# GIN's 256-channel products stored by the input phases and loaded by the middle phases

## The diff under test

The input phases copy each 256-channel product from PSUM to a tile `wide_sb` on ScalarE, take the statistics from that tile, and store it (512 KB per group) in place of `z`. The middle phases load it (512 KB per group) and have no product with `W1`; ScalarE reads the loaded tile. The copies of the window's tiles (`level`) move from ScalarE to GpSimd in the three input phases. The same edits as below in `gin_in` are made in `gin_next`.

```diff
 def gin_in(...)
+        u, wide_sb = sb("u", [P, 2, W]), sb("wide_sb", [P, RING, 2, W])
+        @block.gpsimd
+        def _(pool):
+            paced(pool, level_in(pool, mybir.EngineType.Pool, nc.gpsimd.tensor_copy, level_passed), ring=RING)
...
             def back(i, g, slot):
-                wait(sp, u_down, g + 1, passed_sp)
-                sp.dma_start(block_of(z_cols, g), u_t[:, slot, :]).then_inc(stored[slot], 16)
-            paced(sp, (back, -1), window_in(sp), (front, 4), ring=RING)
+                wait(sp, wide_down, 2 * g + 2, passed_sp)
+                sp.dma_start(block_of(wide_cols, g), wide_sb[:, slot, :, :].rearrange("p h f -> p (h f)")).then_inc(stored[slot], 16)
+            paced(sp, (back, -2), window_in(sp), (front, 4), ring=RING)
...
-                    wait(v, wide, 2 * g + h + 1)
-                    group_stats(nc, stats, h, g, wide_ps[slot % 2][h][:, :], last).then_inc(counted, 1)
-            paced(v, (front, 1), choose_in(v), (back, 0), ring=RING)
+                    wait(v, wide_down, 2 * g + h + 1)
+                    group_stats(nc, stats, h, g, wide_sb[:, slot, h, :], last).then_inc(counted, 1)
+            paced(v, (front, 1), choose_in(v), (back, -1), ring=RING)
...
+            def wide_out(i, g, slot):
                 wait(act, stored[slot], 16 * i)
+                wait(act, counted, 2 * (g - RING + 1))
+                for h in range(2):
+                    wait(act, wide, 2 * g + h + 1)
+                    nc.scalar.copy(wide_sb[:, slot, h, :], wide_ps[slot % 2][h][:, :]).then_inc(wide_down, 1)
-            paced(act, level_in(act, mybir.EngineType.Activation, nc.scalar.copy), (turn_down, 1), down_in(act), ring=RING)
+            paced(act, (wide_out, -1), (turn_down, 1), down_in(act), ring=RING)
...
-                wait(pe, counted, 2 * (g - 1))
+                wait(pe, wide_down, 2 * (g - 1))
 def gin_middle(...)
-                wait(sp, wide, 2 * (g - RING + 1), passed_sp)
-                sp.dma_start(z_t[:, slot, :], block_of(z_cols, g)).then_inc(came[slot], 16)
+                wait(sp, wide_down, 2 * (g - RING + 1), passed_sp)
+                sp.dma_start(wide_in[:, slot, :, :].rearrange("p h f -> p (h f)"), block_of(wide_cols, g)).then_inc(came[slot], 16)
...
+                wait(act, came[slot], 16 * (i + 1))
                 wait(act, product, g - 1)
                 for h in range(2):
-                    wait(act, wide, 2 * g + h + 1)
-                    nc.scalar.activation(wide_sb[:, par, h, :], wide_ps[par][h][:, :], ACT.Relu, bias=affine[:, h, 1:2],
+                    nc.scalar.activation(wide_sb[:, par, h, :], wide_in[:, slot, h, :], ACT.Relu, bias=affine[:, h, 1:2],
                                          scale=affine[:, h, 0:1]).then_inc(wide_down, 1)
...
-            def front(i, g, slot):
-                par = slot % 2
-                wait(pe, came[slot], 16 * (i + 1))
-                wait(pe, wide_down, 2 * (g - 1))
-                for h in range(2):
-                    nc.tensor.matmul(wide_ps[par][h][:, :], m["gin1"][:, layer, h * P:(h + 1) * P], z_t[:, slot, :],
-                                     start=True, stop=True).then_inc(wide, 1)
...
-            paced(pe, (front, 1), *([(turn, -2)] if y_rows is not None else []), (back, 0), ring=RING)
+            paced(pe, *([(turn, -2)] if y_rows is not None else []), (back, 0), ring=RING)
 def program(...)
+    wide_cols = scratch("wide_cols", [G, P, 2 * W])
```

More of the change, by code:

```diff
@@ L1957, in group_stats, with gin_in @@
     return nc.vector.bn_stats(stats[:, h, ds(g * 6, 6)], product)
-def gin_in(nc, k, m, layer, h_rows, sums, z_cols, stats):
+def gin_in(nc, k, m, layer, h_rows, sums, wide_cols, stats):
     with nc.cleanup_on_exit(), ExitStack() as ctx:
@@ L1965, in gin_in @@
         h_in, u_t = (sb(n, [P, RING, W]) for n in ("h_in", "u_t"))
-        u = sb("u", [P, 2, W])
+        u, wide_sb = sb("u", [P, 2, W]), sb("wide_sb", [P, RING, 2, W])
         came, stored = ([sem(f"{n}{r}") for r in range(RING)] for n in ("came", "stored"))
-        u_made, u_turned, u_down, wide, counted, passed_sp = (sem(n) for n in (
-            "u_made", "u_turned", "u_down", "wide", "counted", "passed_sp"))
+        u_made, u_turned, u_down, wide, wide_down, counted, passed_sp = (sem(n) for n in (
+            "u_made", "u_turned", "u_down", "wide", "wide_down", "counted", "passed_sp"))
         spread_ps, spreads, window_in, level_in, choose_in, turn_in, down_in, spread_in = spread_sums(nc, k, ph, "r", sums, u_made, 1, banks=1)
@@ L1972, in gin_in @@
         wide_ps = [[ps(f"wide{n}{h}", [P, 512]) for h in range(2)] for n in range(2)]
+        level_passed = sem("level_passed")
         block = ctx.enter_context(nc.Block())
+        @block.gpsimd
+        def _(pool):
+            paced(pool, level_in(pool, mybir.EngineType.Pool, nc.gpsimd.tensor_copy, level_passed), ring=RING)
         @block.sync
@@ L2009, in turn_down @@
                 wait(act, wide, 2 * (g - RING + 1))
+                nc.scalar.copy(u_t[:, slot, :], u_ps[:, :]).then_inc(u_down, 1)
+            def wide_out(i, g, slot):
                 wait(act, stored[slot], 16 * i)
-                nc.scalar.copy(u_t[:, slot, :], u_ps[:, :]).then_inc(u_down, 1)
-            paced(act, level_in(act, mybir.EngineType.Activation, nc.scalar.copy), (turn_down, 1), down_in(act), ring=RING)
+                wait(act, counted, 2 * (g - RING + 1))
[3 more added lines that the diff above has]
+            paced(act, (wide_out, -1), (turn_down, 1), down_in(act), ring=RING)
         @block.tensor
@@ L2029, in _, with gin_next @@
             paced(pe, (back, 0), (front, 1), spread_in(pe), turn_in(pe), ring=RING)
-def gin_next(nc, k, m, layer, affine, y_cols, sums, z_cols, stats):
+def gin_next(nc, k, m, layer, affine, y_cols, sums, wide_cols, stats):
     with nc.cleanup_on_exit(), ExitStack() as ctx:
@@ L2039, in gin_next @@
         y_in, u_t = (sb(n, [P, RING, W]) for n in ("y_in", "u_t"))
-        h_t = sb("h_t", [P, 2, W])
+        h_t, wide_sb = sb("h_t", [P, 2, W]), sb("wide_sb", [P, RING, 2, W])
         came, stored = ([sem(f"{n}{r}") for r in range(RING)] for n in ("came", "stored"))
-        h_made, u_made, wide, counted, passed_sp = (sem(n) for n in ("h_made", "u_made", "wide", "counted", "passed_sp"))
+        h_made, u_made, wide, wide_down, counted, passed_sp = (sem(n) for n in ("h_made", "u_made", "wide", "wide_down", "counted", "passed_sp"))
         spread_ps, spreads, window_in, level_in, choose_in, turn_in, down_in, spread_in = spread_sums(
@@ L2054, in back @@
             def back(i, g, slot):
-                wait(sp, u_made, g + 1, passed_sp)
-                sp.dma_start(block_of(z_cols, g), u_t[:, slot, :]).then_inc(stored[slot], 16)
-            paced(sp, (back, 0), window_in(sp), (front, 5), ring=RING)
+                wait(sp, wide_down, 2 * g + 2, passed_sp)
+                sp.dma_start(block_of(wide_cols, g), wide_sb[:, slot, :, :].rearrange("p h f -> p (h f)")).then_inc(stored[slot], 16)
+            paced(sp, (back, -2), window_in(sp), (front, 5), ring=RING)
             for slot in range(RING):
@@ L2067, in hidden, with wide_out @@
                                      scale=affine[:, 0, 0:1]).then_inc(h_made, 1)
-            paced(act, level_in(act, mybir.EngineType.Activation, nc.scalar.copy), (hidden, 2), down_in(act), ring=RING)
+            def wide_out(i, g, slot):
+                wait(act, stored[slot], 16 * i)
+                wait(act, counted, 2 * (g - RING + 1))
+                for h in range(2):
+                    wait(act, wide, 2 * g + h + 1)
+                    nc.scalar.copy(wide_sb[:, slot, h, :], wide_ps[slot % 2][h][:, :]).then_inc(wide_down, 1)
+            paced(act, (wide_out, -1), (hidden, 2), down_in(act), ring=RING)
         @block.vector
@@ L2076, in front @@
                 wait(v, wide, 2 * (g - RING + 1))
-                wait(v, stored[slot], 16 * i)
                 nc.vector.scalar_tensor_tensor(u_t[:, slot, :], h_t[:, par, :], m["eps_row"][:, layer:layer + 1], spread_ps[par][:, :],
@@ L2096, in _, with gin_middle @@
             paced(pe, (back, 0), spread_in(pe), turn_in(pe), ring=RING)
-def gin_middle(nc, k, m, layer, z_cols, stats, y_cols, stats2, y_rows=None):
+def gin_middle(nc, k, m, layer, wide_cols, stats, y_cols, stats2, y_rows=None):
     with nc.cleanup_on_exit(), ExitStack() as ctx:
@@ L2103, in gin_middle @@
         sb, ps, sem = ph.sb, ph.ps, ph.sem
-        z_t, y_t = (sb(n, [P, RING, W]) for n in ("z_t", "y_t"))
+        wide_in, y_t = sb("wide_in", [P, RING, 2, W]), sb("y_t", [P, RING, W])
         y_sb = sb("y_sb", [P, RING, W]) if y_rows is not None else None
         wide_sb = sb("wide_sb", [P, 2, 2, W])
-        wide_ps = [[ps(f"wide{n}{h}", [P, 512]) for h in range(2)] for n in range(2)]
         y_ps = [ps("y0", [P, 512]), ps("y1", [P, 512])]
@@ L2110, in gin_middle @@
```

(15 more changed lines are left out.)

## The computation

```python
msg = jax.nn.relu(h[src] + ea)
agg = jax.ops.segment_sum(msg, dst, num_segments=N)
z = (1.0 + eps[i]) * h + agg
z = z @ W1[i] + b1[i]                      # 128 -> 256 channels
z = jax.nn.relu(_bn(z, g1[i], be1[i]))     # mean and variance over all N nodes
z = z @ W2[i] + b2[i]                      # 256 -> 128 channels
h = jax.nn.relu(_bn(z, gn[i], bet[i]))
```

## The kernel as it stood

| what | value |
|---|---|
| median of 3 runs | 10457.1 us |
| the profiled execution's own time | 10444.86 us |
| its span in the trace | 10442.8 us |
| TensorE busy | 8279.5 us (79%) |
| VectorE busy | 6692.9 us (64%) |
| ScalarE busy | 5143.5 us (49%) |
| GpSimd busy | 5023.2 us (48%) |
| mean DMA rate over the span | 166 GB/s |

### Its profile

How to read it: one execution, slowest core, us unless ns; L and a number is a source line. 1 busy time by engine, 2 the same in 40 slices (tenths; PEclk the granted TensorE clock), 3 DMA queues, 4 the chain that set the end, 5 groups by cost and what they waited for, 6 DMA issues and landing times. The chain is left out here.

```text
span 10442.8 us, 212635 instructions
## 1 busy us (share of the span) xinstructions
PE 8279.5 (79%) x44858; PEld 5848.1 (56%) x44859; DVE 6692.9 (64%) x20512; ACT 5143.5 (49%) x13342; POOL 5023.2 (48%) x5910
## 2 busy tenths in 40 slices
PE   5899957689857868867797887569975699657997
PEld 1344435556546657655586776557445564455545
DVE  7999953266685565567797666557335683456738
ACT  0266634334464474474485576235532365324648
POOL 0277757666467707607666756740027400472003
PEclk9999978889889999999998888779987799778996
DMA  0000016522366696698784367456554576446648
GB/s 6 1 3 3 3 46 196 174 66 81 119 227 192 200 309 191 200 311 246 243 298 144 105 220 245 152 164 225 187 168 151 176 233 204 155 150 199 210 151 295
DMA packets 966463, 1735.24 MB, mean 166 GB/s; under 512 B 178651, under 2 KB 181856, under 8 KB 965852
## 3 DMA queue, kind: packets, MB, share of 16 engines
q1 hardware_dynamic: 828124, 1496.58, 42.8%
q0 software_dynamic: 137984, 234.70, 8.9%
HBM read 982.48 MB, written 748.13 MB: 166 GB/s over the span
## 5 line engine op out<-in xcount | busy, mean ns | idle before, releaser
L773 POOL DMA_INDIRECT rows<-h,idx x1568 | 1551.1, 989 | 503.7 <-issue 466.6
L877 DVE TENSOR_TENSOR acc<-acc,part 128x128 f32 (+1 forms) x2744 | 842.4, 307 | 1373.1 <-issue 590.4
L1926 POOL MEMSET power<- 128x2 f32 (+1 forms) x6 | 0.6, 99 | 2173.4 <-POOLq L2101 1108.0
L1700 PE MATMUL spread<-z,select 128*128 128x128 f32 x4704 | 686.2, 292 | 291.2 <-issue 167.6
L936 PE MATMUL in<-ident,rows 128*128 128x128 f32 x1176 | 266.4, 367 | 738.6 <-DMA rows<-h,idx 738.6
L1700 PEld LDWEIGHTS spread<-z,select 128*128 128x128 f32 x4704 | 606.8, 202 | 364.7 <-issue 224.4
L2149 ACT ACTIVATE wide_sb<-wide,affine 128x512 f32<-128x512 f32 x588 | 455.9, 777 | 571.7 <-PE wide L2179 511.8
L489 PE MATMUL look<-table,lo_t 128*128 128x392 f32 x1568 | 698.9, 527 | 6.7
L1957 DVE BATCH_NORM_STATS2 stats<-y 128x512 f32 (+2 forms) x294 | 204.8, 697 | 714.3 <-PE y L2187 714.3
L265 POOL DMA_INDIRECT sorted_r<-out_rows,idx x392 | 381.2, 973 | 578.1 <-DVE idx L391 426.7
L1725 POOL TENSOR_TENSOR inverse<-spread,minus_half 128x4 f32<-128x4 f32 x392 | 468.4, 1195 | 376.8 <-DVE spread L1738 376.8
(11 more groups left out here) (365 smaller groups left out, 23461.6 us busy)
## 6 DMA issues: line engine op xcount, KB each, us to landing
near<-sum_r SPq DMA_DIRECT2D x686, 256.0 KB
sum_r<-sum_sb SPq DMA_DIRECT2D x392, 256.0 KB
own<-self_q SPq DMA_DIRECT2D x294, 256.0 KB
plus<-groups SPq DMA_DIRECT2D x294, 256.0 KB
sum_r<-acc SPq DMA_DIRECT2D x294, 256.0 KB
groups<-u_t SPq DMA_DIRECT2D x294, 256.0 KB
z_t<-groups SPq DMA_DIRECT2D x294, 256.0 KB
groups<-y_t SPq DMA_DIRECT2D x294, 256.0 KB
```

Of the source, the lines that this page charges most:

```text
L773: nc.gpsimd.indirect_dma_start(rows[:, ring, j, :], None, table, bass.IndirectOffsetOnAxis(ap=idx[:, ring, j:j + 1], axis=0)).then_inc(cam ...
L877: nc.vector.tensor_tensor(to, to, of, ALU.add).then_inc(gathered, 1)
L1700: t = nc.tensor.matmul(spread_ps[par][:, j * P:(j + 1) * P], of[:, par, j, :], by[:, par, j, :], start=True, stop=True)
```

## Forecast, written ahead of the run

The prediction took TensorE to bound the input and middle phases before, and DMA at 311 GB/s after; gains of 110 and 97 us less a 37 us cost gave 170 us less, 10287, forecast as 10290 us, range 10180 to 10400.

## Timing with the edit

New time over old: 0.9749, so faster.

| | before | with the change |
|---|---|---|
| median | 10449.22 us (4 runs, 10438.47 to 10463.47) | 10191.5 us (4 runs, 10181.54 to 10206.74) |
| ratio | 1 | 0.9749, 95% interval 0.9737 to 0.9762 |
| profiled execution's own time | 10444.86 us | 10198.95 us |
| its span | 10442.8 us | 10197.3 us |

What follows compares the result with a forecast made beforehand.

Steps and rivals of the forecast that it cites:

- the sum: Middle phases give 110 and 97 us, gin_next costs 37, gin_in stays with TensorE: 170 us less, 10287 us.
- the first two middle phases: Over their 196 groups, a group goes from 3.93 to 3.37 us, which gives 110 us.
- the input phases of layers 1 and 2: In gin_next, 196 groups go from 3.18 to 3.37 us each, which costs 37 us.
- the last middle phase: Over its 98 groups, a group goes from 3.52 to 2.53 us, which gives 97 us.
- the price of the transfers: DMA traffic per group priced at 311 GB/s: 3.37 us for 1.05 MB, 2.53 for 0.786 MB.
- DMA becomes the bound: In the middle phases and gin_next, DMA at 311 GB/s sets a group's time: 3.37 us, or 2.53 in the last middle phase.
- the time of a group before the change: From rate and bytes: 3.59 us in gin_in, 3.18 in gin_next, 3.93 in two middle phases, 3.52 in the last.
- The way to slower: gin_next waits for DMA, clock falls to 0.67, TensorE's 3.14 us become 4.69: 296 us more, about 10550; slower 0.09.
- The copies on GpSimd: GpSimd's four copies of 0.30 us per group in the input phases are hidden.
- Larger rows in the transfers could lift the rate a little: Larger rows in the DMA transfers might raise the rate slightly above the assumed 311 GB/s; no size given.

## Looking back

### Why the prediction was right, and which term of it was not

**The main cause of the measured outcome** is the product with `W1` that the middle phases (the three stretches that apply the norm and multiply by `W2`) no longer make. Together with the product by `W2` it had kept TensorE busy for the whole of them, and without it they take 267 us less, and the program 258. The proof is the changed kernel with only this product made again, its transfers left heavier: 10463.4 us against 10452.3 of before, and middle phases of 374.3, 374.3 and 331.2 us against 373.3, 373.3 and 331.1. The forecast of 10290 us, range 10180 to 10400, named this cause and the direction; 10191.5 us lies 11.5 us inside the range's lower end, since the gain was 258 us and not 170. That it lies inside is in part luck: the sum was too pessimistic by 87 us in the first two middle phases and by 34 us in the input phases of layers 1 and 2, and too optimistic by 26 us in the last middle phase, and it left out 14 us of later starts.

**The step that failed** is the price of the transfers: "The highest steady rate that the trace shows is 311 GB/s", hence 3.37 us for the 1.05 MB of a group, and "DMA becomes the bound" at that rate. 311 GB/s was what one other phase, the program's last, drew at a DMA share of 0.94, and no ceiling. With the change the first two middle phases draw 361 GB/s each; the same bytes reach 410 to 412 when a load is issued earlier. So 275 us for 98 groups is about 2.8 us a group, not 3.37, and the two phases gave 197 us where 110 were forecast.

**A second error hid a part of this one.** The forecast read the time of a group before the change as bytes over rate: 3.93 us in the first two middle phases, 3.52 in the last, 3.18 in the input phases of layers 1 and 2. The phases' lengths over 97 steps give 3.85 (373.3 us), 3.41 (331.1) and 3.07 (298.6 and 296.8). With these, and the rest as forecast, the gain would have been about 121 us and not 170, and the forecast about 10336 us.

**The input phases of layers 1 and 2 (`gin_next`) were to lose 37 us to the transfers** (3.18 to 3.37 us a group). They lost 2.8 us together: at 334 to 336 GB/s their 1.05 MB a group still fit beside TensorE, which stays busy for 283 of 295 us and 289 of 290. This is the same mis-sized rate.

**The last middle phase was to give 97 us and gave 71**, at 2.68 us a group and not 2.53, though it drew only 289 GB/s. What held it was no rate but a loop: SyncE issues the load of a group only behind the store of the `y` of four groups earlier, and from one copy of y over issue (1.61 us), transfer (5.45 us) and engines (4.32 us) to the copy four groups on took 11.4 us on one trip in the trace; the phase as a whole took 10.7 us for four groups. Loads issued ahead of the stores brought this phase to 215.8 us, and eight buffers in place of four for the tiles of the middle phases, with the stores first as in the change, to 182.0. The first two middle phases went round the same loop: 275 us with the change, 247 with the loads first, 240 with eight buffers. With eight buffers TensorE ends the last phase again, busy for 179.6 of 180 us. The product by `W2` alone (141.2 us for 75 groups in the trace of before) is an estimated 183 us for this phase, a bound that the forecast did not price. So the forecast's "DMA becomes the bound" is right only in that the load comes last in the chain; the bound was when it was asked for.

**Not in the sum:** each middle phase starts 4.8 us later than before, 14 us in all. Its first load and the last store before it are twice as large; that this is the reason was not tested apart.

**The way to slower did not come.** It needed TensorE to wait in `gin_next` and the granted clock to fall from 2.4 GHz to 0.67 of it on average, as in the last phase. TensorE hardly waited there (289 of 290 us busy in layer 2), and the clock in the input phases stayed at 0.99 to 1.00, the 2.4 GHz level. In the middle phases TensorE did wait, and the clock was 0.99 to 1.00 there too.

**The copies on GpSimd** were forecast as hidden, and are. The move also brings nothing: with the copies left on ScalarE the program takes 10191.1 us against 10191.5, though ScalarE is then busy for 269 of 270 us. And the forecast's "Larger rows in the transfers could lift the rate a little" is not borne out: with rows of 2 KB in place of 4 KB the program takes 10191.8 us. At the rate of the runs with earlier loads it was not tested.

### What to carry to other kernels

To trade a second matmul for traffic, price the traffic at what the queue can carry, not at what the busiest phase of the old kernel drew: here that was 311 GB/s, and the same queue carried 412. A DMA share near 1 does not say that the queue is full. Where a load is waited for while its issue stands behind a wait of the same loop, the loop may be the bound; one line that issues loads first, or more buffers, tells the two apart (275 us fell to 247 and to 240 here). Before work is moved to another engine, add it up as it runs back to back: four copies cost 0.91 us and not 4 x 0.293 us.

### What the runs showed of the hardware

The 16 DMA engines show a busy share of 1.02 at 368 GB/s (in 260 us of the second middle phase) and of 1.04 at 412 GB/s (with eight buffers), for the same mixture of loads and stores on one queue. The share hardly moved while the rate rose by 12%, so near 1 it does not tell how much more the queue could carry.

One core alone moved 412 GB/s between HBM and SBUF, reads and writes together, with transfers of 256 and 512 KB. The Trainium skill, in "HBM Reference" under "Specifications (TRN2)", puts a core that streams alone at about 425 GB/s, well above a share of about 358; the trace agrees with its 412, between the two and 3% below the first. The Trainium skill's "DMA: Bandwidth & Descriptors", under "Where 436 GB/s comes from", says that for transfers between HBM and SBUF the HBM side binds at about 358; here the measured 412 decides.

The two passes of ScalarE over 512 columns take 0.80 us each from the loaded tile (median 802 ns), where they took 0.78 us from PSUM (777 ns).
